# Attention by single heads in stacks of 50 rows, with exponentials of one head beside maxima of a later one

### Which function is being tuned?

```python
# x: (2, 1024, 512) float32; 32 query heads, 8 key/value heads, 16 wide; feed-forward 1376 wide
q = (ln(x) @ Wq.T).reshape(bsz, q_len, NH, HD).transpose(0, 2, 1, 3)
k = (ln(x) @ Wk.T).reshape(bsz, q_len, NKV, HD).transpose(0, 2, 1, 3)
v = (ln(x) @ Wv.T).reshape(bsz, q_len, NKV, HD).transpose(0, 2, 1, 3)
q = _apply_rope(q, cos, sin)
k = _apply_rope(k, cos, sin)
logits = jnp.einsum('bhqd,bhkd->bhqk', q, jnp.repeat(k, GROUPS, axis=1)) * scale
logits = jnp.where(causal[None, None], logits, jnp.finfo(logits.dtype).min)
attn = jax.nn.softmax(logits, axis=-1)
x = x + jnp.einsum('bhqk,bhkd->bhqd', attn, v) (heads joined) @ Wo.T
x = x + (silu(ln(x) @ w_gate.T) * (ln(x) @ w_up.T)) @ w_down.T
```

### What does the change do?

A head now has three parts of 16 rows under each other in one operand, keys (upper, upper, lower) and queries (upper, lower, upper), 48 rows for the maxima, and 50 for the exponentials with two rows for the negated maxima against ones. A score is one pass. A head lies in the lower or the upper 64 rows (`HALF_OF`), packed by six DMAs. Heads go singly: 9 slots of 512 columns, the exponentials 17 slots behind the maxima, thus two heads on and in the other half. VectorE reads a query tile's maxima in one instruction over two banks, so nothing is joined. The values' projection stands whole ahead of the maxima, and no idle transposes follow them. Keys and queries are projected in smaller pieces; the rope's last addition goes to GpSimd (`add_sin`). The feed-forward part stays, apart from buffers. The diff, cut to its core:

```diff
-PAIRS = [(0, 2), (4, 6), (1, 3), (5, 7)]
-HEADS = [pair[lane] for pair in PAIRS for lane in range(LANES)]
-NP = len(PAIRS)
+NP = NKV // LANES
+HALF_OF = [0, 1, 1, 0, 0, 1, 1, 0]
+STACK_K, STACK_E = 3 * HD, 3 * HD + 2
 GROUP = 2 * HD
...
-STEPS = [[(t, q0, min(CHUNK, COLS - q0)) for q0 in range(GCOLS * t, COLS, CHUNK)] for t in range(ST - 2)]
-STEPS += [[(t, GCOLS * t, COLS - GCOLS * t) for t in (ST - 2, ST - 1)]]
-UNITS = [(j, [u]) for j in range(ST - 2) for u in STEPS[j]] + [(ST - 2, STEPS[ST - 2])]
-NU, NS = len(UNITS), len(STEPS)
-LEAD = 4
-SPLIT_AT = ST // 2
-MAX_UNITS = [[(1, 0, 2 * P)]] + [[(g, CHUNK, P * (g + 1))] for g in (4, 5, 6)]
-MAX_UNITS += [[(2, 0, 3 * P), (0, 0, P)], [(3, 0, CHUNK)], [(7, CHUNK, 2 * CHUNK)]]
-MAX_UNITS += [[(g, 0, CHUNK)] for g in (4, 5, 6, 7)]
-NM = len(MAX_UNITS)
+E_UNITS = [[(0, 0, 512)], [(0, 512, 512)], [(1, 128, 512)], [(1, 640, 384), (7, 896, 128)], [(2, 256, 512)],
+           [(2, 768, 256), (6, 768, 256)], [(3, 384, 512)], [(3, 896, 128), (5, 640, 384)], [(4, 512, 512)]]
+STEPS = [[0], [1, 7], [2, 6], [3, 5], [4]]
+LAST_UNIT = [1, 3, 5, 7, 8]
+M_UNITS = [[(3, 0, 512)], [(7, 0, 512)], [(7, 512, 1024)], [(6, 0, 512)], [(6, 512, 896), (0, 0, 128)], [(5, 0, 512)],
+           [(5, 512, 768), (1, 0, 256)], [(4, 0, 512)], [(4, 512, 640), (2, 0, 384)]]
+M_READS = [[3], [7], [6, 0], [5, 1], [4, 2]]
+FILLED_AT = [0, 2, 4, 6, 8]
+NU, NS, ND = len(E_UNITS), len(STEPS), len(M_READS)
+TURN_AT = NU + 1
+LAG = NU + 8
+SLOTS = NKV * NU + LAG
...
+def exp_at(k):
+
+    n, u = divmod(k - LAG, NU)
+    return (n, u) if n >= 0 else (None, None)
+
+
+def turn_at(k):
+
+    n, u = divmod(k - TURN_AT, NU)
...
+    return [(n, j) for n in range(NKV) for j in range(NS) if LAG + NU * n + LAST_UNIT[j] + PV_LATER[j] == k]
...
-        k_twice = sb("k_twice", [P, 2, SEQ], F32R)
-        k_rest = sb("k_rest", [P, 2, SEQ], F32R)
-        q_both = sb("q_both", [P, 2, COLS], F32R)
-        q_neg = sb("q_neg", [P, 2, COLS], F32R)
-        probs = sb("probs", [P, PRING, LANES, COLS])
+        k_stack = sb("k_stack", [P, NP, SEQ], F32R)
+        q_stack = sb("q_stack", [P, NP, COLS], F32R)
...
+        def base_of(n):
+
+            return P // 2 * HALF_OF[n]
+
+        def mask_rows(n):
+
+            return slice(base_of(n), base_of(n) + GCOLS // GH)
...
+            def pack(n, part, to, src, done):
+
+                row = base_of(n) + part * HD
+                sp.dma_start(to[row:row + HD, n // 2, :].bitcast(F32), src[n * HD:(n + 1) * HD].bitcast(F32)).then_inc(done[n], 16)
+
+            def pack_k(n):
+                pack(n, 0, k_stack, k_hi, k_in)
+                pack(n, 1, k_stack, k_hi, k_in)
+                if n == 0:
+                    sp.wait_ge(lower_done, HALVES)
+                row = base_of(n) + 2 * HD
+                sp.dma_start(k_stack[row:row + HD, n // 2, :].bitcast(F32).rearrange("p (c k) -> p c k", c=HALVES),
+                             k_lo[n * HD:(n + 1) * HD, :, :].bitcast(F32)).then_inc(k_in[n], 16)
+
+            def pack_q(n):
+                pack(n, 0, q_stack, q_hi, q_in)
+                pack(n, 2, q_stack, q_hi, q_in)
+                if n == 0:
+                    sp.wait_ge(lower_done, len(ROPES))
+                pack(n, 1, q_stack, q_lo, q_in)
...
+            sp.wait_ge(ones_set, 1)
+            sp.wait_ge(upper_done, HALVES)
+            for n in range(3):
+                pack_k(n)
+            sp.wait_ge(upper_done, len(ROPES))
+            for n in range(3):
+                pack_q(n)
+            pack_k(3)
+            pack_q(3)
+            store_neg(0)
+            for n in (4, 5):
+                pack_k(n)
+                pack_q(n)
+            store_neg(1)
+            for n in (6, 7):
+                pack_k(n)
+                pack_q(n)
...
+            def add_sin(r):
+                pool.wait_ge(sin_done, r + 1)
+                pool.tensor_tensor(by_cos[r], by_cos[r], by_sin[r], ALU.add).then_inc(roped, 1)
...
+            def exp_unit(n, u):
+                i = RING_AT["exp", n, u]
+                step = NS * n + u // 2
+                if u % 2 == 0 and step >= PRING:
+                    act.wait_ge(pv_done, step - PRING + 1)
+                act.wait_ge(ring_filled, NU * n + u + 1)
+                at = u % 2 * CHUNK
+                act.activation(probs[:, step % PRING, at:at + CHUNK], ring_ps[i % ERING], ACT.Exp, scale=SCALE
+                               ).then_inc(ring_read, 1)
...
+            def copy_o(n):
+
+                odd, pair = n % 2, n // 2
+                act.wait_ge(pv_done, NS * (n + 1))
+                if n == 0:
+                    act.wait_ge(masks_in, 32)
+                if pair:
+                    act.wait_ge(sums_moved, pair)
+                    act.wait_ge(attn_done, pair)
+                act.activation(o_sums[:, odd, :], o_ps, ACT.Copy, scale=half_rows[:, 1 - odd:2 - odd]).then_inc(o_copied, 1)
+                act.activation(o_vals[:, odd, :], o_ps, ACT.Copy, scale=half_rows[:, odd:odd + 1]).then_inc(o_copied, 1)
...
+            def max_read_of(n, d):
+
+                i = ND * n + d
+                dve.wait_ge(scores_max, i + 1)
+                if d == 0 and n >= 2:
+                    dve.wait_ge(neg_turned, n - 1)
+                at = 0
+                for g in M_READS[d]:
+                    cols = P * (g + 1)
+                    done = dve.tensor_reduce(maxima[:, n % 2, g:g + 1], max_ps[i % MRING][:, at:at + cols], X, ALU.max)
+                    at += cols
+                done.then_inc(max_read, 1)
...
+            rotate(0)
+            rotate(1)
+            lower(0)
+            rotate(2)
+            lower(1)
+            rotate(3)
+            lower(2)
+            lower(3)
+            for n in range(NKV):
+                for d in range(ND):
+                    max_read_of(n, d)
+                    if d == 1 and n >= 1:
+                        rest_of_neg(n - 1)
+                    if n >= 4 and n % 2 == 0:
+                        if d == 1:
+                            move_sums(n // 2 - 2)
+                        if d in (2, 3):
+                            invert_half(n // 2 - 2, d - 2)
+            rest_of_neg(LAST)
...
+            def exp_scores(n, u):
+                i, at, pieces = RING_AT["exp", n, u], 0, []
+                rows = slice(base_of(n), base_of(n) + STACK_E)
+                for t, q0, cols in E_UNITS[u]:
+                    pieces.append((ring_ps[i % ERING][:, at:at + cols], t, q0, cols))
+                    at += cols
+                for to, t, q0, cols in pieces:
+                    mm = pe.matmul(to, k_stack[rows, n // 2, t * P:(t + 1) * P], q_stack[rows, n // 2, q0:q0 + cols],
+                                   start=True, stop=q0 != GCOLS * t, skip_group_check=True)
+                return mm, [(to[:, 0:GCOLS], later, own_rows) for to, t, q0, _ in pieces if q0 == GCOLS * t]
+
+            def max_scores(n, u):
+                i, at, masked = ND * n + (u + 1) // 2, CHUNK if u and u % 2 == 0 else 0, []
+                rows = slice(base_of(n), base_of(n) + STACK_K)
+                for g, k0, k1 in M_UNITS[u]:
+                    to = max_ps[i % MRING][:, at:at + k1 - k0]
+                    mm = pe.matmul(to, q_stack[rows, n // 2, g * GCOLS:(g + 1) * GCOLS], k_stack[rows, n // 2, k0:k1],
+                                   start=True, stop=k1 != P * (g + 1), skip_group_check=True)
+                    if k1 == P * (g + 1):
+                        masked.append((to[:, k1 - k0 - P:], own_rows, later))
+                    at += k1 - k0
+                return mm, masked
+
+            def mask(n, masked, mm):
+                rows = mask_rows(n)
...
-            for k in range(KT):
-                values_by_rows(0, k)
-            for k in range(NP * NM + NM + LEAD):
-                p, e = divmod(k - NM - LEAD, NU)
-                if p >= 0:
-                    exp_scores(p, e)
-                if k < NP * NM:
-                    max_scores(k)
-                if NM < k <= NP * NM + 1 and k % NM == 1:
-                    turn_max(k // NM - 1)
-                if k < KT:
-                    values_by_rows(1, k)
-                if k in (KT, KT + 1):
-                    turn_values(k - KT)
-                if p < 0:
-                    keep_warm(3)
-                    continue
-                j = UNITS[e][0]
-                if e == LAST_UNIT[j] and j >= 2:
-                    times_values(p, j - 2)
-                if e < 2 and p >= 1:
-                    times_values(p - 1, NS - 2 + e)
-                if p == LAST_PAIR and e in (5, 7, 9):
+                queries(c, 0)
+            for piece in (2, 3):
+                for k in range(KT):
+                    keys(piece, k)
+            for c in range(QC):
+                queries(c, 1)
+            for c in range(HALVES):
+                for k in range(KT):
+                    values_by_rows(c, k)
+            turn_values(0)
+            for k in range(SLOTS + NU):
```

(179 more changed lines are left out.)

326 lines of the change are left out of this document (100 added, 226 removed).

### What did one profiled run look like?

How to read it: one execution, slowest core, us unless ns; L and a number is a source line. 1 busy time by engine, 2 the same in 40 slices (tenths; PEclk the granted TensorE clock), 3 DMA queues, 4 the chain that set the end, 5 groups by cost and what they waited for, 6 DMA issues and landing times.

```text
span 237.1 us, 4118 instructions; the slowest of 8 cores (222.2 to 237.1 us)
## 1 busy us (share of the span) xinstructions
PE 211.2 (89%) x1684; PEld 154.8 (65%) x1684; DVE 121.4 (51%) x244; ACT 96.0 (41%) x164; POOL 58.1 (25%) x64
## 2 busy tenths in 40 slices
PE   4579970799999999999999999997996899999994
PEld 4467950567656675567655765565672799999992
DVE  3597784114364595134862258537337374555412
ACT  3686232006300172134723264476445653434111
POOL 6359100000000001020205202055900016575510
PEclk9999996555555555555555555897999999999999
DMA  6991021000450400044000500081160035100002
GB/s 139 294 321 54 4 44 30 15 3 11 79 177 0 138 0 0 4 140 174 0 0 4 178 3 1 3 286 73 61 252 0 3 90 115 33 0 3 0 0 88
DMA packets 8002, 16.71 MB, mean 70 GB/s; under 512 B 2128, under 2 KB 2384, under 8 KB 7984
## 3 DMA queue, kind: packets, MB, share of 16 engines
q1 hardware_dynamic: 7984, 16.46, 23.3%
HBM read 14.81 MB, written 0.52 MB: 65 GB/s over the span
## 4 chain that ended last, share of the span: by engine, by line
PE 76%; DVE 11%; ACT 5%; issue 3%; DMA 2%; SPq 1%; DVEq 0%; ACTq 0%
PE banks L1140 13%; PE banks L1046 9%; PE banks L996 8%; PE banks L1024 8%; PE banks L997 8%; PE banks L1152 6%; PE banks L1025 5%; PE banks L920 5%; PE banks L1065 3%; PE banks L957 3%; DMA x_in<-in_x_keys 2%; PE banks L999 2%; PE banks L1053 2%; DVE stats L683 1%; DVE x_in L724 1%
## 5 line engine op out<-in xcount | busy, mean ns | idle before, releaser
L759 DVE TENSOR_REDUCE maxima<-banks 128x1 f32<-128x512 f32 (+3 forms) x96 | 49.2, 552 | 59.9 <-PE banks L999 49.0
L550 ACT ACTIVATE probs<-banks 128x1024 f32<-128x1024 f32 (+3 forms) x44 | 37.5, 874 | 51.4 <-PE banks L1028 46.3
L996 PE MATMUL banks<-k_twice,q_both 32*128 32x512 f32 (+3 forms) x96 | 44.2, 678 | 9.4 <-issue 9.2
L997 PE MATMUL banks<-k_rest,q_neg 32*128 32x512 f32 (+3 forms) x96 | 37.0, 535 | 0.0
L1024 PE MATMUL banks<-q_both,k_twice 32*128 32x512 f32 (+3 forms) x96 | 30.7, 594 | 1.8 <-ACT probs L550 1.8
L996 PEld LDWEIGHTS banks<-k_twice,q_both 32*128 32x128 f32 x96 | 20.1, 298 | 17.9 <-issue 11.2
L440 POOL TENSOR_TENSOR wo_lo<-wo_raw,wo_hi 128x512 fp32r<-128x512 f32 x4 | 5.1, 1274 | 83.1 <-ACT wo_hi L589 83.1
L1140 PE MATMUL banks<-xn_hi,up_hi 128*128 128x256 f32 (+1 forms) x88 | 24.9, 283 | 0.4 <-DVE xn_lo L893 0.4
L1046 PE MATMUL banks<-probs,v_all 128*32 128x256 f32 (+7 forms) x384 | 24.8, 405 | 0.0
L1140 PE MATMUL banks<-xn_lo,up_hi 128*128 128x256 f32 (+1 forms) x88 | 24.8, 282 | 0.0
L1140 PE MATMUL banks<-xn_hi,up_lo 128*128 128x256 f32 (+1 forms) x88 | 24.8, 282 | 0.0
(11 more groups left out here) (131 smaller groups left out, 369.7 us busy)
## 6 DMA issues: line engine op xcount, KB each, us to landing
up_raw<-in_wgu_t SPq DMA_DIRECT2D x10, 512.0 KB, 3.9
wd_raw<-in_wd_t SPq DMA_DIRECT2D x10, 256.0 KB, 4.1
x_in<-in_x_keys SPq DMA_DIRECT2D x8, 256.0 KB, 7.0
wo_raw<-in_wo_t SPq DMA_DIRECT2D x4, 256.0 KB, 2.8
w_raw<-in_wqkv_t SPq DMA_DIRECT2D x1, 768.0 KB, 10.7
w_raw<-in_wqkv_t SPq DMA_DIRECT2D x1, 512.0 KB, 8.9
cos<-in_cos_t SPq DMA_DIRECT2D x1, 512.0 KB, 11.5
sin<-in_sin_t SPq DMA_DIRECT2D x1, 512.0 KB, 12.4
```

What stands on the lines that cost most here:

```text
L550: act.activation(probs[:, (NS * p + j) % PRING, :, at:at + cols], exp_banks[i % ERING][:, :, 0:cols], ACT.Exp, scale=SCALE).then_inc(ring_ ...
L759: done = dve.tensor_reduce(maxima[:, p % 2, col:col + 1], bank[:, at:at + k1 - k0], X, ALU.max)
L996: pe.matmul(to, q_both[rows, odd, queries], k_twice[rows, odd, k0:k1], start=True, stop=False)
L997: mm = pe.matmul(to, q_neg[rows, odd, queries], k_rest[rows, odd, k0:k1], start=False, stop=not diagonal)
```

### How fast was the old version?

| what | value |
|---|---|
| time, median of 3 runs | 239.48 us (239.12 to 239.98) |
| the profiled execution's own time | 238.63 us |
| its span, slowest core (core 2) | 237.1 us; other cores 222.2 to 237.0 |
| mean granted TensorE clock by core | 0.747 to 0.831 of full; core 2: 0.755 |
| busy: TensorE, its weight loads, VectorE, ScalarE, GpSimd | 89%, 65%, 51%, 41%, 25% |
| granted clock, 0 to 30 us / 40 to 140 us / 170 us on (core 2) | 1.00 / 0.50 / 1.00 |
| chain that ended last | TensorE 76%, VectorE 11%, ScalarE 5% |

### Faster or slower?

Run time went up by 2.8%.

The change made the kernel slower: 246.0 us (median, 244.67 to 246.61) against 239.3 us (238.99 to 239.98) beside it, a ratio of 1.0275 (95% interval 1.0201 to 1.0349). Times are medians of all executions of a kernel, while ratios leave out those in which one half of the chip ran slower than the other at a lower clock, so the two can differ by a few tenths of a per cent.

The account below looks back on a forecast made before the run. Bound by the road to the first exponential, then TensorE at half clock: exponentials 28 us earlier and eight heads in 70 us end them 52 us earlier; 239.5 - 52 + 3 is about 190 us, range 178 to 206.

Parts of the forecast that it names:

- The exponentials start about 28 us earlier.: Ahead of the first exponential: maxima from about 40 us, 11.7 us for 17 slots, 2 us turned maxima; start near 53 us.
- A head takes about 9.5 us at half clock.: Attention, per head: 9 slots of 0.5 us, masks 1.8, values 2.4 and waits 0.8, about 9.5 us.
- Two passes for two heads stream as many columns as one pass each for one head, and the second weight load goes.: Attention scores: columns streamed stay the same; maxima pieces that ran alone and the second weight load go; no separate size.
- Part of the attention runs at full clock, so a head takes 8.8 us in the mean.: Attention: VectorE sets some 7.5 us a head at full clock; eight heads at about 8.8 make 70 us.
- The other side: half clock stays through the feed-forward part, 242 us.: Feed-forward part, roughly 50 us: half clock from first maxima stays, costing all gained, about 242 us; chance of slower 0.05.

### Why was the prediction wrong?

I had forecast 190 us with a range of 178 to 206; it became 246.0 us.

**The main cause: at TensorE's half clock (granted 0.50, 1.2 GHz) the new form costs as much for a head as the old one, 14.6 us against 14.25, and the changed attention stays at that clock on every core, from 46 us to 168 us or later.** The kernel before had full clock (1.00) for a part of its attention, at 18.5 us for a pair of heads instead of 28.5. In the changed kernel every score product works on 50 or 48 rows of TensorE's array and every mask product on 32, and short runs of probabilities times values, on all 128 rows, stand between them. With the masks on 64 rows and the values in fewer, longer runs, and nothing else changed, a head at half clock fell to 12.9 us, the granted clock from 60 to 160 us went from 0.50 on all eight cores to 0.58 to 0.78, and the time from 246.0 to 223.6 us, which is 7% below the kernel before (ratio 0.931). Each edit alone left the clock at 0.50 to 0.53 and gave 233.3 us (masks) and 242.25 us (values). So it is shown that this arrangement of the products costs both time at half clock and the full clock; by what property it costs the clock is not shown.

The sum on core 2, from the first and last exponential of either kernel: the part ahead of them fell from 81.56 to 60.32 us (-21.2), the exponentials grew from 94.7 to 118.5 us (+23.8), and the rest of the span from 60.9 to 65.3 us (+4.4); together +7.0 us, as the spans say (237.1 and 244.1). Where the +23.8 lie is read from the first exponential of the fifth head, before and after:

```profile
136.48 1.02 ACT L550 ACTIVATE probs<-banks 128x1024 f32<-128x1024 f32 x1 [0.93 <-PE banks L1028]
```

```profile
118.91 0.60 ACT L581 ACTIVATE probs<-banks 128x512 f32<-128x512 f32 x1 [1.46 <-PE banks L1024]
```

The first four heads, at half clock in both kernels, took 54.9 us before and 58.6 after: +3.7 us are the form. The last four took 39.7 and 59.9 us, +20.2; there the kernel before had full clock for some 23 us. If the form costs another 3.7 us there, about 16 us are the clock; that is an estimate.

Step by step:

- *The exponentials start about 28 us earlier.* Right in kind, and it was 21.2 us. I let VectorE set the pace of the first maxima, at 11.7 us for 17 slots (a slot is 512 columns of a head's scores). But for 1.3 us TensorE set it, and they took 15.6 us: 0.72 us for a pass of 512 columns and 0.21 us for its mask. They began at 44.4 us, not 40, behind a wait of 3.58 us for packed rows.
- *A head takes about 9.5 us at half clock.* This step failed, and by my sum it is the larger part of the miss: it was 14.6 us, and eight times the 5.1 us are 41 of the 56 us between 190 and 246. By terms, from the timeline of one head on core 2 (78.26 to 92.88 us): the nine slots of passes took 6.8 us where I had put 4.5; the masks 2.2 where I had 1.8; the values 4.65 (four runs of 1.01 to 1.02 us and one of 0.59) where I had 2.4; and the wait for the negated maxima with their transpose 1.0 where I had 0.8. For the values I had misread a row: the run of 1.94 us for 256 columns was one tile of keys for two heads, not four tiles. I had also compared with a mean of 11.8 us a head, which mixes both clocks; at half clock the kernel before took 14.25 us, so that I had promised a gain of 4.75 us a head, of which nothing came.
- *Two passes for two heads stream as many columns as one pass each for one head, and the second weight load goes.* The columns were right, the gain was not. In the kernel before, the second pass started 0.59 us behind the first and the mask 0.43 us behind the second, so the pair of passes took 1.02 us for two heads. Two stacked passes take 1.44 us, and 1.2 us even with the masks on 64 rows. The single pass is then priced like the dearer one of the two (0.59 us), not like their mean; what makes up the difference, no run shows.
- *Part of the attention runs at full clock, so a head takes 8.8 us in the mean.* This step failed too. In my sum it was worth 8 x (9.5 - 8.8) = 5.6 us; against the kernel before it is the largest loss, the 16 us above. The clock of that kernel came back on its own at 93 to 150 us, and I took that for granted in a kernel whose TensorE works in a different pattern. The changed one didn't keep a clock that it was given, either: after 24 spare products on all rows in the first exponential's slot it was 0.97 from 66 to 72 us and 0.50 from 72 us on, lost about when TensorE waited 0.94 us for negated maxima.
- *The other side: half clock stays through the feed-forward part, 242 us.* The time was near, the place was not, so that was luck. The clock was missing in the attention; over most of the feed-forward part it was back. On core 2 it came back behind 180 us, 6 us after the last exponential, which accounts for a part of the 4.4 us that the tail grew:

```profile
180.00:190.00 10.00, 8.25 (x51) 4.78 (x50) 5.63 (x17) 2.40 (x5) 0.00 (x0) 0.77 0.00 1
190.00:200.00 10.00, 7.85 (x64) 7.61 (x65) 5.22 (x14) 5.92 (x13) 0.00 (x0) 1.00 0.01 2
```

Two explanations that lie near were tried and fell. The idle wait ahead of the first maxima (3.6 us) isn't the reason: filled with 24 products, and with one more in each slot of maxima from the third on, the clock still fell to 0.50 at about 50 us, and the kernel took 257.8 us. Nor are the missing idle transposes: with three of them back in each slot the clock was 0.50 all the same, and the kernel took 260.3 us.

For the stops at changes of size, the Trainium skill, "TensorEngine Tiling (Array Packing)", section Key Properties, says that a change of the tiling mode, not of the tile alone, drains TensorE. The trace agrees: mask behind pass 0.72 us with 32 rows and 0.60 us with 64, and mask to next pass 0.21 and 0.09 us. On the clock, "TensorE: Matmul & The Clock Gate" in the Trainium skill, section Part 1, tells that the throttled state is the default and activity releases it. Where 24 products of 512 columns on all rows stood in one run, the trace agrees: the clock rose from 0.50 to 1.00 within the run, at 63.1 to 65.6 us on the eight cores. The profile's busy share doesn't order the kernels by clock: TensorE was "busy" 95.9 of 100 us at 0.50 and 80.8 at 0.78, where at the faster clock it waits longer for the negated maxima.

What stays open: how much of the effect on the clock belongs to the masks and how much to the runs of values, since neither alone did it; whether the masks act by the stops or by the rows that they put to work; and whether passes of 50 and 48 rows could keep the clock for a whole attention. For the last there is a rival that no run tests: in the kernel with both edits each of the 34 falls of the clock within the attention, and after the burst of 24 products each of the eight, lies in a wait of TensorE of 0.8 us or more or at most 1.2 us behind it, mostly the wait for the negated maxima. It can't be the whole reason, as with spare products among the first maxima the clock fell without any wait, and the kernel before kept it over waits of up to 0.9 us.

### What carries over to other kernels?

Where products follow each other in one stream on TensorE, try one row size for all: small masks on 32 rows between passes on 50 and 48 cost 1.2 us of a head's 14.6, and masks on all 64 rows of the half won that back. When a stage runs partly at half clock, read the old kernel's cost at half clock (14.25 us a head here) and not its mean (11.8), price the change at half clock throughout, and treat the return of the clock as something that a new pattern may lose. When two passes are folded into one, look at what each of the two costs (0.59 and 0.43 us here) before counting one of them as gain. And look for the waits that grow when TensorE gets faster: here the one for the negated maxima went from 0.59 to 1.18 us a head.

### What did the runs show of the hardware that was not expected?

- TensorE at 95.9% busy in the profile ran at 1.2 GHz for over 110 us on all eight cores; with the masks on 64 rows and the values in longer runs, at 80.8 to 92.4% busy, it was granted 0.58 to 0.78.
- A raised clock was lost again in the middle of work without a gap in the profile: from 1.00 to 0.50 at about 50 us, with maxima and a spare product of 512 columns on 128 rows in turn.
- Where exponentials and maxima stood side by side, losses of the clock went with short waits: after a burst of 24 products it was lost on all eight cores in a wait of 0.94 us or at most 0.3 us behind it.
- Two small edits that gave 12.7 and 3.8 us alone gave 22.4 us together, more than their sum of 16.5. The interval of the last time is wide (some 3 us either way); the clock, 0.50 to 0.53 with either and 0.58 to 0.78 with both, says it more plainly.
